# First attention reordered: two tiles' scores and softmax before the last two searches

**Profiler page.** How to read it: one execution, slowest core, us unless ns; L and a number is a source line. 1 busy time by engine, 2 the same in 40 slices (tenths; PEclk the granted TensorE clock), 3 DMA queues, 4 the chain that set the end, 5 groups by cost and what they waited for, 6 DMA issues and landing times.

```text
span 319.2 us, 6501 instructions
## 1 busy us (share of the span) xinstructions
PE 281.6 (88%) x2672; PEld 216.6 (68%) x2672; DVE 187.2 (59%) x349; ACT 108.6 (34%) x203; POOL 108.8 (34%) x104
## 2 busy tenths in 40 slices
PE   7868957899999986799759999999999999998683
PEld 2524546686687675677637778788888888877573
DVE  3054996613493297336938676556666666667741
ACT  2201244431142352522326654244444243332210
POOL 3011333201022055511513867266655253222321
PEclk9999999999999996999579999799999999999977
DMA  7949039590000027030021373230002000000001
GB/s 238 418 163 403 30 134 415 78 166 0 2 2 0 2 59 140 3 66 1 7 62 36 78 152 68 68 64 4 1 7 63 0 2 2 0 2 0 2 0 66
DMA packets 35516, 23.99 MB, mean 75 GB/s; under 512 B 29848, under 2 KB 33568, under 8 KB 33952
## 3 DMA queue, kind: packets, MB, share of 16 engines
q1 hardware_dynamic: 35296, 23.06, 25.3%
q0 software_dynamic: 192, 0.52, 0.6%
HBM read 23.06 MB, written 0.52 MB: 74 GB/s over the span
## 4 chain that ended last, share of the span: by engine, by line
PE 64%; DVE 19%; issue 4%; DMA 4%; POOL 3%; ACT 2%; SPq 1%; POOLq 0%; DVEq 0%; ACTq 0%
PE banks L639 12%; PE banks L523 8%; PE banks L675 7%; PE banks L727 7%; PE banks L688 5%; PE banks L714 5%; PE banks L530 4%; DMA big<-in_ctxT 4%; PE banks L583 4%; PE banks L441 2%; DVE PT L1453 2%; PE banks L699 2%; DVE PT L1459 1%; DVE top8i L1322 1%; DVE top L1320 1%
## 5 line engine op out<-in xcount | busy, mean ns | idle before, releaser
L1182 POOL TENSOR_TENSOR w_lo<-raw,w_hi 128x512 fp32r<-128x512 f32 x32 | 41.0, 1304 | 32.0 <-ACT w_hi L869 32.0
L1191 POOL TENSOR_TENSOR o_lo<-w,o_hi 128x512 fp32r<-128x512 f32 x16 | 20.4, 1275 | 51.6 <-ACT o_hi L869 51.6
L1146 POOL TENSOR_TENSOR E<-E,recip 128x1024 f32<-128x1024 f32 x8 | 15.2, 1901 | 42.9 <-DVE recip L1388 25.4
L523 PE MATMUL banks<-xnT,w 128*128 128x256 f32 x128 | 29.3, 382 | 0.2 <-ACT xnT L869 0.2
L1480 DVE TENSOR_REDUCE mx<-banks 128x8 f32<-128x512 f32 x16 | 11.1, 692 | 27.3 <-PE banks L688 27.3
L523 PEld LDWEIGHTS banks<-xnT,w 128*128 128x128 f32 x128 | 23.8, 190 | 3.5 <-issue 0.3
L1002 ACT ACTIVATE w<-banks,qk_bias 128x512 f32<-128x512 f32 x16 | 11.0, 690 | 43.2 <-PE banks L639 43.2
L1503 DVE SCALAR_TENSOR_TENSOR w<-banks,v_bias,w 128x1024 f32<-128x1024 f32 x16 | 20.4, 1276 | 5.9 <-PE banks L714 5.9
L1171 POOL TENSOR_TENSOR E<-E,recip 128x512 f32<-128x512 f32 x16 | 16.7, 1043 | 20.4 <-DVE recip L1494 20.4
L639 PE MATMUL banks<-x_hi,w_hi 128*128 128x512 f32 x64 | 23.2, 444 | 0.4 <-ACT V L869 0.4
L714 PE MATMUL banks<-PT,V 64*128 64x128 f32 x256 | 18.9, 288 | 5.1 <-ACT PT L869 5.1
(11 more groups left out here) (139 smaller groups left out, 564.3 us busy)
## 6 DMA issues: line engine op xcount, KB each, us to landing
big<-in_ctxT SPq DMA_DIRECT2D x8, 1024.0 KB, 8.7
raw<-in_w_qk SPq DMA_DIRECT2D x16, 256.0 KB, 3.8
raw<-in_w_v SPq DMA_DIRECT2D x8, 256.0 KB, 4.4
raw<-in_w_o SPq DMA_DIRECT2D x32, 64.0 KB, 2.4
w<-in_w2q SPq DMA_DIRECT2D x1, 1024.0 KB, 4.6
w<-in_w2k SPq DMA_DIRECT2D x1, 1024.0 KB, 6.7
w<-in_w2v SPq DMA_DIRECT2D x1, 1024.0 KB, 8.7
w<-in_w2o SPq DMA_DIRECT2D x1, 1024.0 KB, 12.2
```

The costliest lines, as they stand in the source:

```text
L523: last = mm(into[:, D * i:D * i + D], w[:, c, j * P:(j + 1) * P], xnT[:, c, 2 * P * pair:2 * P * pair + 2 * P], start=(c == 0), stop=(c == ...
L1182: nc.gpsimd.tensor_tensor(low, whole, high, ALU.subtract).then_inc(w_lo_made, 1)
L1191: nc.gpsimd.tensor_tensor(o_lo[:, h % 2, :], oT[:, h % 2, :], o_hi[:, h % 2, :].bitcast(F32), ALU.subtract)\
```

**Old kernel.**

| what | value |
|---|---|
| median of three runs | 318.05 us |
| the profiled execution's own time | 321.05 us |
| its span in the trace | 319.2 us |
| TensorE matmul busy | 281.6 us, 88% of the span |
| VectorE busy | 187.2 us, 59% |
| ScalarE busy | 108.6 us, 34% |
| GpSimd busy | 108.8 us, 34% |
| mean granted TensorE clock | 0.957 |
| chain that ended last: TensorE, VectorE, DMA | 64%, 19%, 4% of the span |

**Reference program.**

```python
# stage 1, q = layernorm(x): 16 heads of 16, all sharing one key and one value
qp = jnp.einsum('bld,ed->ble', q, Wq)
scores = jnp.einsum('bld,bmd->blm', qp, kv)            # kv: 1,024 context rows
idx = jnp.argmax(scores, axis=-1)
mem = jnp.take_along_axis(kv, idx[..., None], axis=1)  # one row for each token
mk, mv = jnp.split(jnp.einsum('bld,ed->ble', mem, Wkv), 2, axis=-1)
qh = qp.reshape(b, l, h, dh).transpose(0, 2, 1, 3)
attn = softmax(jnp.einsum('bhld,bmd->bhlm', qh, mk) * scale)
out = jnp.einsum('bhlm,bmd->bhld', attn, mv)
x = x + einsum('bld,ed->ble', merged(out), Wc)
# stage 2: x = x + causal_attention(layernorm(x)), 16 heads of 64
# stage 3: x = x + eight experts of attention(layernorm(x)), gated, two for each token
```

**Patch.** PSUM pair 1 is no longer used for matches: the third match goes to pair 3, as the first and the fourth do. On all engines the calls of the first attention are put into another order: scores and softmax of tile 0 and tile 1 come before the searches of tile 2 and tile 3. The loads of the second stage's weights wait for the third and fourth gather to be issued, where they waited for the fourth gather's data. The first transposes of the second stage go to bank 7, and its odd projections come ahead of the even ones. GpSimd's gathers 0 to 2 stand ahead of `scale1(0)` in its list as before; only the `root` of the first pair moves.

```diff
@@ -77,7 +77,7 @@
 
         pair_of_banks = [ctx.enter_context(nc.psum_tensor(f"banks{2 * i}{2 * i + 1}", [P, 1024], F32)) for i in range(4)]
         bank = [pair_of_banks[i // 2][:, 512 * (i % 2):512 * (i % 2) + 512] for i in range(8)]
-        MATCH_PAIR = (3, 0, 1, 3)
+        MATCH_PAIR = (3, 0, 3, 3)
         KV_BANK = (5, 4, 5, 5)
         PROJECTED = 12
 
@@ -294,8 +294,11 @@
                     sp.dma_start(w1kv[:, :, :], A["w1kv"]).then_inc(ld["w1kv"], 16)
             sp.dma_start(w1c[:, :, :], A["w1c"]).then_inc(ld["w1c"], 16)
 
-            sp.wait_ge(ld_mem[NT - 1], 16)
             for name, dst in (("w2q", w2q), ("w2k", w2k), ("w2v", w2v), ("w2o", w2o)):
+                if name == "w2q":
+                    sp.wait_ge(rows_asked, 3)
+                if name == "w2v":
+                    sp.wait_ge(rows_asked, 4)
                 sp.dma_start(dst[:, :, :], A[name]).then_inc(ld[name], 16)
             sp.dma_start(rw1[:, :, :], A["rw1"]).then_inc(ld["router"], 16)
             sp.dma_start(rw2[:, :], A["rw2"]).then_inc(ld["router"], 16)
@@ -430,8 +433,7 @@
 
             def match(t):
 
-                if t == NT - 1:
-                    pe.wait_ge(match_read, 1)
+                wait(pe, match_read, (0, 0, 1, 3)[t])
                 pe.wait_ge(q1_copied, t // 2 + 1)
                 for b in range(2):
                     pe.wait_ge(ld_ctx[2 * t + b], 16)
@@ -478,8 +480,6 @@
                 core_scores(Tile(t), lambda c, b: q1T[:, c, t * P + 64 * b:t * P + 64 * b + 64], None, 0)
 
             def transposes1(t):
-                if t == 0:
-                    pe.wait_ge(match_read, 3)
                 core_transposes(Tile(t))
 
             def heads1(t):
@@ -490,6 +490,8 @@
                     pe.wait_ge(ld["w1c"], 16)
                 pe.wait_ge(o_copied, t + 1)
                 pe.wait_ge(match_read, NT)
+                if t == 2:
+                    pe.wait_ge(xT_copied, 3)
                 for c in range(C):
                     last = mm(bank[6 + t // 2][:, D * (t % 2):D * (t % 2) + D], OT[:, t, c, :], w1c[:, c, :],
                               start=(c == 0), stop=(c == C - 1))
@@ -498,11 +500,11 @@
 
             def transpose_xn2(pair):
                 if pair == 0:
-                    pe.wait_ge(k1_copied, NT)
-                    pe.wait_ge(v1_copied, NT)
+                    pe.wait_ge(match_read, NT)
+                    transpose_xn(1, pair, bank[7])
                 else:
                     pe.wait_ge(p2_act, PROJECTED // 2)
-                transpose_xn(1, pair, bank[5])
+                    transpose_xn(1, pair, bank[5])
 
             def project(n):
 
@@ -514,6 +516,9 @@
                 if n % 2 == 0:
                     into, made = bank[5], p2_even
                     wait(pe, p2_act, n // 2)
+                    if n == 0:
+                        pe.wait_ge(k1_copied, NT)
+                        pe.wait_ge(v1_copied, NT)
                 else:
                     into, made = bank[6 + pair], p2_odd
                     wait(pe, p2_dve, n // 2)
@@ -747,44 +752,44 @@
             mem_transposes(0)
             keep_warm(1, bank[2], ident, some)
             kv1(0)
+            scores1(0)
             match(2)
             mem_transposes(1)
-            scores1(0)
             kv1(1)
+            scores1(1)
+            transposes1(0)
             match(3)
+            heads1(0)
             mem_transposes(2)
-            scores1(1)
             kv1(2)
-            transposes1(0)
-            heads1(0)
             scores1(2)
+            transposes1(1)
+            heads1(1)
             y1(0)
             mem_transposes(3)
-            transposes1(1)
+            y1(1)
             kv1(3)
-            heads1(1)
-            y1(1)
+            transposes1(2)
             scores1(3)
-            transposes1(2)
 
             transpose_xn2(0)
+            project(1)
             heads1(2)
             project(0)
             y1(2)
-            project(1)
+            project(3)
+            transposes1(3)
             project(2)
-            transposes1(3)
-            project(3)
             heads1(3)
+            project(5)
+            y1(3)
             project(4)
-            y1(3)
-            project(5)
+            project(7)
             project(6)
-            project(7)
+            project(9)
             project(8)
-            project(9)
+            project(11)
             project(10)
-            project(11)
             transpose_xn2(1)
 
             scores2(0)
@@ -1029,30 +1034,30 @@
             copy_memT(0)
             copy_k1(0)
             kblk1(0)
+            core_exp(Tile(0))
             copy_memT(1)
             copy_k1(1)
             kblk1(1)
-            core_exp(Tile(0))
+            core_copy_pT(Tile(0))
+            core_exp(Tile(1))
+            core_copy_o(Tile(0))
             copy_memT(2)
             copy_k1(2)
             kblk1(2)
-            core_copy_pT(Tile(0))
-            core_exp(Tile(1))
-            core_copy_o(Tile(0))
+            core_copy_pT(Tile(1))
+            core_copy_o(Tile(1))
+            core_exp(Tile(2))
             copy_memT(3)
-            core_copy_pT(Tile(1))
             copy_k1(3)
-            core_exp(Tile(2))
-            core_copy_o(Tile(1))
             kblk1(3)
             core_copy_pT(Tile(2))
 
-            copy_xT(1, 0, bank[5])
+            copy_xT(1, 0, bank[7])
+            core_copy_o(Tile(2))
             core_exp(Tile(3))
-            core_copy_o(Tile(2))
             copy_projected(0)
+            core_copy_pT(Tile(3))
             copy_projected(2)
-            core_copy_pT(Tile(3))
             core_copy_o(Tile(3))
             copy_projected(4)
             copy_projected(6)
@@ -1206,8 +1211,8 @@
             scale1(0)
             gather(3)
             scale1(1)
+            root(STAGE_NORM[1][0])
             scale1(2)
-            root(STAGE_NORM[1][0])
             scale1(3)
             root(STAGE_NORM[1][1])
             scale2(0)
@@ -1514,28 +1519,28 @@
             mask_of_pairs()
             search(0)
             search(1)
+            kblk1(0)
             copy_v1(0)
-            kblk1(0)
+            core_softmax(Tile(0))
+            sum1(0)
+            kblk1(1)
             search(2)
-            core_softmax(Tile(0))
+            core_softmax(Tile(1))
             copy_v1(1)
-            kblk1(1)
-            sum1(0)
+            sum1(1)
+            kblk1(2)
             search(3)
-            core_softmax(Tile(1))
-            kblk1(2)
             copy_v1(2)
-            sum1(1)
             core_softmax(Tile(2))
+            sum1(2)
+
+            add_y(0, 0, y_made)
             kblk1(3)
-            sum1(2)
-
-            add_y(0, 0, y_made)
+            norm_y(0, 0)
             copy_v1(3)
-            norm_y(0, 0)
             core_softmax(Tile(3))
+            copy_projected(1)
             sum1(3)
-            copy_projected(1)
             copy_projected(3)
             add_y(0, 1, y_made)
             copy_projected(5)
```

More of the change, by code:

```diff
@@ L1516, in _ @@
             search(1)
+            kblk1(0)
             copy_v1(0)
-            kblk1(0)
+            core_softmax(Tile(0))
+            sum1(0)
+            kblk1(1)
             search(2)
-            core_softmax(Tile(0))
+            core_softmax(Tile(1))
             copy_v1(1)
-            kblk1(1)
-            sum1(0)
+            sum1(1)
+            kblk1(2)
             search(3)
-            core_softmax(Tile(1))
-            kblk1(2)
             copy_v1(2)
-            sum1(1)
             core_softmax(Tile(2))
-            kblk1(3)
             sum1(2)
             add_y(0, 0, y_made)
+            kblk1(3)
+            norm_y(0, 0)
             copy_v1(3)
-            norm_y(0, 0)
             core_softmax(Tile(3))
+            copy_projected(1)
             sum1(3)
-            copy_projected(1)
             copy_projected(3)
```

**Outcome.** The kernel became slower. It took 341.80 us, the median of four runs (337.50 to 345.69), against 318.90 us for the kernel before (four runs, 316.37 to 322.95). The 341.80 us lie 0.80 us above the upper end of the predicted range, 341; the ratio times the 318.05 us known before gives 339.2 us, inside it.

What follows compares the result with a forecast made beforehand. The prediction took the stage as bound by a chain through VectorE's searches and softmax, GpSimd's gathers and divisions, and TensorE, with no engine full. It summed 318 + 10 (late projections) + 5 (clock) = 333 us, range 325 to 341.

Steps and rivals of the forecast that it cites:

- The chain of starts: First attention: divisions wait behind gathers and a root on GpSimd; second-stage projections start near 68 us, 10 us lost.
- the clock: TensorE idles about 4 us three times and its granted clock falls: 3 us at the first gap, 1 us at each other.
- The rivals: Named for reordering GpSimd's list alone: VectorE's order is the cause, 335 us or more; TensorE's order, above 330 us.
- The strongest way to no slowdown: First division and its transposes run early, waits overlap, clock holds; about 4 us of 10 remain, 322 us; same 0.12.
- Earlier weights: Second stage's weights, loaded earlier: claimed to remove no wait on this path; no size given.

**Why the prediction was right in direction and mechanism, and low in size.**

**The main cause.** GpSimd works through one list in order, and the change left its gathers ahead of its divisions while it moved the searches, for which the gathers wait, behind the softmax. So three divisions whose reciprocals were ready at 32.08, 44.93 and 62.26 us started at 38.25, 53.88 and 66.64 us. With nothing altered but GpSimd's list, each division ahead of the gather or root before it, the kernel took 325.36 us instead of 341.80, and its ratio to the kernel before fell from 1.066 to 1.028 (intervals 1.048 to 1.085 and 1.022 to 1.034), so more than half of the loss was gone; the second stage's projections began at 59.83 us instead of 74.68, and at 58.09 in the kernel before. The change put the lists of TensorE, ScalarE and VectorE into the new order, and on GpSimd moved one root only. The Trainium skill states the frame for this in "Trainium Architecture — The Big Picture", section "Inside one NeuronCore": each engine has its own instruction stream, and streams meet only at semaphores. The trace agrees: GpSimd kept its own order beside the new order of the others, and the first division, ready at 32.08 us, started at 38.25, right behind the gather that had waited for VectorE.

**The chain of starts.** The prediction gave the third gather at 37.3 us, the first three divisions at 38.4, 52.4 and 62.3, the fourth match at 41.4, the projections at 68. The trace has 37.24; 38.25, 53.88 and 66.64; 42.11; and 74.68. The first of them hold to 0.2 us, the fourth match to 0.7, and the later ones drift by 1.5, 4.3 and 6.7 us. Of the 16.6 us by which the projections are late, about 7.0 are steps on the path that ran at half clock: three sets of transposes (0.88 each), the fourth match (0.56), heads (0.42), two output projections (0.95 and 0.89), the small transposes (0.19 and 0.46) and the last scores (0.93). That leaves 9.5 us of waiting, where the prediction said 10. The drift is this clock: less the steps at half clock ahead of each, the second and third division and the projections come to 52.4, 61.9 and 67.6 us, where 52.4, 62.3 and 68 were predicted.

**The step that was mis-sized: the clock.** The prediction added 3 us at the first idle and 1 us at each other, 5 in all. Beside the 7.0 us above, the first two projections and the heads between them lost 1.78, 0.69 and 0.41 us, so the trace has about 9.9 us on the path: 1.4 us behind the first idle, 3.3 behind the second and 5.2 behind the third. The error was to price the first idle by a stretch of sixteen matmuls in the second stage that took 6.69 us instead of 3.72, and to give the other two 1 us each without a reason; behind the second and third idle nearly every step of TensorE was on the path. With extra matmuls in the three idles the kernel took 335.62 us, 18.8 us above the kernel before instead of 22.9, so a part of this is shown by a run, though the clock fell elsewhere in that execution. The Trainium skill's "TensorE: Matmul & The Clock Gate", section "What's actually happening", has two rates for the array, 1.2 GHz after idling and 2.4 GHz when busy. The trace agrees: the stretch from 55.8 to 63.7 us was granted 0.50, the one from 82.1 to 90.0 us 1.00, and the same eight transposes took 1.97 and 1.04 us there.

**The step that was missing: odd projections first.** The change also put the odd projections ahead of the even ones, and the prediction gave this no term. TensorE waited 0.79 us for VectorE's copy of an odd projection, which VectorE took only after adding the second pair's output, and 0.69 us for ScalarE's copy of the last even one, now the last of all. Put back in the old order, on top of the divisions ahead and extra matmuls, the waits were gone; the time, 323.27 against 324.17 us, does not tell them from nothing. Waiting, clock and these two give 9.5 + 9.9 + 1.5 = 20.9 us of the 21.2 by which the second stage's first scores came late.

**The rivals.** VectorE's order, with the searches behind the softmax, was the same in the kernel that took 325.36 us, and so was TensorE's: neither costs the greater part by itself. With the fourth match alone put back ahead of tile 0's transposes on TensorE, the kernel took 340.81 us: that order is a link of the chain, and putting it back gains nothing that can be told from noise. With the gathers behind the divisions and only the root left ahead of the third one, it took 331.82 us, a ratio of 1.044, so the root's place is worth about 5 us of the loss. The strongest way to no slowdown, a first division that runs early, did not occur: the first division started at 38.25 us, 38.36 before, held by its place behind the third gather, which was issued at 37.24.

**Earlier weights.** That loading the second stage's weights earlier removes no wait on this path holds: the first projection waited for ScalarE's copy in both traces.

**What stays open.** With the divisions ahead, extra matmuls and the old order of projections, the kernel took 323.27 us against 318.69, a ratio of 1.012 (1.008 to 1.017). The trace puts the rest ahead of the projections, which began at 63.33 us against 58.09, and where the clock was at half again and the extra matmuls themselves stood in the way. That the clock is all of it was not shown. With the divisions ahead alone, the projections began at 59.83 us; less the transposes, scores and small transposes that ran at half clock (0.88, 0.93 and 0.46), that is an estimated 57.6 us against 58.09 before. That half microsecond is spent again: the heads of tile 2 (0.69 us), which stood in the wait ahead of the first projection, now come behind it. So even undisturbed this order had next to nothing to give.

**What to carry to other kernels.**

When the order of work changes on one engine, go through the list of every other engine that feeds it: a call that waits holds back all calls behind it, also those that are ready. In a profile this is a call with no idle time of its own, right behind one with a long wait, while its own input ended long before. And price an idle of TensorE by all the matmuls on the path behind it at half clock, not by the idle alone.

**What the runs showed that was not expected.**

The clock fell after short idles too: with the divisions ahead the stretch from 53.7 to 59.0 us was granted 0.51 after an idle of 1.47 us, where the kernel before held 1.00 across its idle of 1.76 us at 46.4 us, and lost it after one of 2.44 us at 120.6 us. And it did not fall in the same place each time: the third match ran 3.70 us in the changed kernel's trace and 5.92 us in that of the kernel with extra matmuls, whose lists are the same up to there. The idles for the gathered rows ahead of it were 1.54 and 1.99 us; in the two kernels with the divisions ahead and extra matmuls, behind idles of 2.06 and 2.01 us, it took 3.70 us again. Behind extra matmuls the transposes took 1.04 to 1.09 us instead of 1.97, but a block of them could itself meet the half clock, one extra matmul taking up to 1.91 us instead of 0.93, and so become the delay.
